# Second attention: the reciprocal root of the variance moved from GpSimd to ScalarE and VectorE

## The chip, the cores and the metric

The kernel runs on one core of one Trainium2 chip. The metric is the device time of one execution in microseconds. Three runs of the kernel before took 2791.02, 2793.45 and 2799.6 us; the median, 2793.45 us, is the time before.

## The reference, cut to what matters

The model has two layers over 32 batches of 112 rows with 256 numbers each. The change is in the second layer's attention. Its input is the first layer's output, of which one part (the routed experts' contribution) is still to be added to each row; the row is then normalised and becomes the query:

```python
def _layernorm(x, axis=-1, eps=1e-05):
    m = jnp.mean(x, axis=axis, keepdims=True)
    v = jnp.var(x, axis=axis, keepdims=True)
    return (x - m) / jnp.sqrt(v + eps)

x = x + jnp.tanh(g_ffn[0]) * _L0_ffn_ref(_layernorm(x, axis=-1), ...)      # top 8 of 64 experts
x = x + jnp.tanh(g_xattn[1]) * _L1_xattn_ref(_layernorm(x, axis=-1), ctx_1024, ..., 16)
x = x + jnp.tanh(g_ffn[1]) * _L1_ffn_ref(_layernorm(x, axis=-1), ...)
```

In `_L1_xattn_ref` each of 16 heads sees every 16th key of the context (23 keys a head, 368 in all). There are the products Q, K and V, scores, a softmax over the 23 keys, the values' product and the output product.

## The kernel before, in words

The program runs one stage after the other: the first attention, the first layer's shared and routed experts, the second attention (`strided_attention`, L1926), and the second layer's experts. Only the second attention is touched. It takes one batch (112 rows on 112 partitions) after the other, with four batches in flight at different ages. `pipeline_by_four` (L1915) calls each engine's `step(s, t, f, g)`: `g` is the youngest batch, whose rows are loaded and gathered, `f` the next (statistics, z, the q, k and v products), then `s` (scores, softmax), and `t` the oldest (values' product, output, store). Each engine has its instructions in one hand-written order and meets the others through semaphores alone:

- SP (L2022 to L2048) loads row numbers (L2028), weights (L2029), rows (L2032) and keys (L2038) of batch g. The load of row numbers waits for the additions of the batch before the last.
- GpSimd (L2050 to L2076) gathers the eight experts' rows of batch g by indirect DMA (L2060), four, then makes the reciprocal root for batch f: epsilon is added to the variance (L2070), the sum is raised to the power -0.5 (L2072), and then it issues the other four gathers.
- VectorE (L2129 to L2210) adds gathered rows to x (L2147; the last three of batch f, then L2152 and L2156 for its mean and variance `mv`), takes the scores' maxima and subtracts them for batch s (L2164, L2168), then waits for `rstd` of batch f and makes `shift` = -mean x rstd (L2174), masks k (L2180), normalises batch t's output (L2186, L2190), adds two gathered rows of g, masks v (L2200), adds the output product to x (L2205), and adds three more gathered rows of g.
- ScalarE (L2078 to L2127) copies batch t's transposed probabilities (pT, L2098), makes batch s's exponential (L2101), z = x * rstd + shift for batch f (L2106), copies its transpose (L2110), adds biases to o and q (L2090), and issues the store of batch t (L2123). Ahead of the loop it makes the gate's tanh (L2085). Its functions need tables; the loads of them (ACT_TABLE_LOAD) are nowhere in the source, the build places them by itself.
- TensorE (L2212 to L2288) transposes the probabilities (L2232), makes scores (L2240), k (L2248), the values' product (L2257), three quarters of v (L2222), then waits for z and transposes it (L2265), transposes o (L2270), and makes the rest of v, q (L2277) and the output product (L2285, L2286).

So the ring of a batch is: variance (L2156), root (L2070, L2072), shift (L2174), z (L2106), its transpose (L2265), q (L2277), the output product (L2285, L2286), its addition (L2205), the additions of the next batch's gathered rows (L2147), and the next variance.

The reciprocal root before, on GpSimd:

```python
wait_apart(pool, mv_done, f.count(1, 1), pool_passed)
nc.gpsimd.tensor_scalar(var_eps[:, :], mv[:, 1:2], LN_EPS, None, ADD).then_inc(eps_done, 1)
pool.wait_ge(eps_done, f.count(1, 1))
nc.gpsimd.tensor_tensor(rstd[:, :], var_eps[:, :], half[:, :], ALU.pow).then_inc(rstd_done, 1)
```

Of the kernel before, what the change touches and what calls it, by code (L numbers as in the profile page):

```python
# [8 lines left out]
ALU = mybir.AluOpType  # L9
ACT = mybir.ActivationFunctionType  # L10
AX = mybir.AxisListType
LN_EPS = 1e-5
SUB, MUL, ADD = ALU.subtract, ALU.mult, ALU.add
# [49 lines left out]
def wait_apart(eng, sem, value, passed):  # L63


    eng.wait_ge(sem, value)
    eng.sem_inc(passed, 1)
# [11 lines left out]
def make_identity(nc, pool, ident, sem):  # L79
    nc.gpsimd.memset(ident[:, :], 0.0).then_inc(sem, 1)  # L80
    pool.wait_ge(sem, 1)
    nc.gpsimd.affine_select(out=ident[:, :], in_=ident[:, :], compare_op=ALU.not_equal, fill=1.0,
                            base=0, pattern=[[-1, 128]], channel_multiplier=1).then_inc(sem, 1)
# [1831 lines left out]
def pipeline_by_four(eng, nb, step):  # L1915

    for s in range(-2, 2):
        step(*(Step(0, s + k) if 0 <= s + k < nb else None for k in (0, -1, 1, 2)))
    with eng.Fori(0, (nb - 4) // 4) as i:
        for off in range(2, 6):  # L1920
            step(Step(i, off), Step(i, off - 1), Step(i, off + 1), Step(i, off + 2))
    for s in range(nb - 2, nb + 1):
        step(*(Step(0, s + k) if 0 <= s + k < nb else None for k in (0, -1, 1, 2)))


def strided_attention(nc, x, ys, slots, weights, ctx_T, gate_in, WqT, WkT, WvT, WoT, biasT, bo, key_mask, value_mask, x_out):  # L1926


    NB, Q, D = x.shape
    H = 16  # L1930
    DH = D // H
    TOP = slots.shape[2]
# [13 lines left out]
    with ExitStack() as st:  # L1946
        def sb(name, shape, dt=F32):
            return st.enter_context(nc.sbuf_tensor(name, shape, dt))

        def sem(name):  # L1950
            return nc.alloc_semaphore(name)
# [3 lines left out]
        bias = sb("c_bias", [128, 3 * CC])  # L1955
# [3 lines left out]
        kmask = sb("c_key_mask", [128, HALF])  # L1959
        vmask = sb("c_value_mask", [CK, OW])  # L1960
        ident = sb("c_ident", [128, 128])
        half = sb("c_half", [Q, 1])
        cT = [sb(f"c_cT{p}", [128, CC, KEYS]) for p in range(2)]
        x_in = [sb(f"c_x_in{p}", [Q, D]) for p in range(4)]
        slot_now = [sb(f"c_slot{p}", [Q, TOP], U32) for p in range(2)]
# [1 line left out]
        got = [[sb(f"c_got{p}_{k}", [Q, D]) for k in range(TOP)] for p in range(2)]  # L1967
        stats = sb("c_stats", [Q, 6])
        mv = sb("c_mv", [Q, 2])
        var_eps = sb("c_var_eps", [Q, 1])  # L1970
        rstd = sb("c_rstd", [Q, 1])
        shift = sb("c_shift", [Q, 1])
        z = sb("c_z", [Q, D])
# [12 lines left out]
        w_in, small_in, ident_ok, gate_ok, heads_ok = (  # L1986
            sem(n) for n in ("c_w_in", "c_small_in", "c_ident_ok", "c_gate_ok", "c_heads_ok"))
# [1 line left out]
        x_in_in, stored = ([sem(f"c_{n}{p}") for p in range(4)] for n in ("x_in_in", "stored"))  # L1989
        arrived = [[sem(f"c_arrived{p}_{k}") for k in range(TOP)] for p in range(2)]  # L1990
        added = sem("c_added")
        stats_done, mv_done, eps_done, rstd_done, shift_done, z_done = (
            sem("c_" + n) for n in ("stats_done", "mv_done", "eps_done", "rstd_done", "shift_done", "z_done"))
        zT_mm, zT_done, k_mm, k_done, q_mm, q_done, v_mm, v_done = (
            sem("c_" + n) for n in ("zT_mm", "zT_done", "k_mm", "k_done", "q_mm", "q_done", "v_mm", "v_done"))
        s_mm, peak_done, e32_done, exp_done = (sem("c_" + n) for n in ("s_mm", "peak_done", "e32_done", "exp_done"))
# [3 lines left out]
        pool_passed, dve_passed = sem("c_pool_passed"), sem("c_dve_passed")  # L2000
# [49 lines left out]
        @block.gpsimd  # L2050
        def _(pool):
            make_identity(nc, pool, ident, ident_ok)
            nc.gpsimd.memset(ones[:, :], 1.0).then_inc(ident_ok, 1)
            nc.gpsimd.memset(half[:, :], -0.5).then_inc(ident_ok, 1)
            pool.wait_ge(ident_ok, 4)

            def gather(g, start, stop):
                p = g.parity
                for k in range(start, stop):
                    nc.gpsimd.indirect_dma_start(out=got[p][k][:, :], out_offset=None, in_=ys,  # L2060
                                                 in_offset=bass.IndirectOffsetOnAxis(ap=slot_now[p][:, k:k + 1], axis=0)
                                                 ).then_inc(arrived[p][k], 16)

            def step(s, t, f, g):
                if g is not None:
                    wait_apart(pool, slot_in[g.parity], g.uses(2, 1), pool_passed)
                    gather(g, 0, 4)
                if f is not None:
                    wait_apart(pool, mv_done, f.count(1, 1), pool_passed)
                    nc.gpsimd.tensor_scalar(var_eps[:, :], mv[:, 1:2], LN_EPS, None, ADD).then_inc(eps_done, 1)  # L2070
                    pool.wait_ge(eps_done, f.count(1, 1))
                    nc.gpsimd.tensor_tensor(rstd[:, :], var_eps[:, :], half[:, :], ALU.pow).then_inc(rstd_done, 1)  # L2072
                if g is not None:
                    gather(g, 4, TOP)

            pipeline_by_four(pool, NB, step)  # L2076

        @block.scalar  # L2078
        def _(act):
            small = [(gate, gate_in.partition_broadcast(Q)), (bo_row, bo.unsqueeze(0)), (bias, biasT), (kmask, key_mask),  # L2080
                     (vmask, value_mask)]
            for dst, src in small:
                act.dma_start(dst[:], src).then_inc(small_in, 16)
            act.wait_ge(small_in, 16 * len(small))
            nc.scalar.activation(gate[:, :], gate[:, :], ACT.Tanh).then_inc(gate_ok, 1)  # L2085

            def biased(dst, src, first_bias):
                for c in range(CC):
                    cols = slice(c * Q, (c + 1) * Q)
                    last = nc.scalar.activation(dst[:, cols], src[:, cols], ACT.Identity, bias=bias[:, first_bias + c:first_bias + c + 1])  # L2090
                return last

            def step(s, t, f, g):
                if t is not None:
                    act.wait_ge(pT_mm, t.count(1, 1))
                    if not t.first(1):
                        act.wait_ge(o_mm, t.count(1))
                    nc.scalar.activation(pT[:, :], pT_ps, ACT.Copy).then_inc(pT_done, 1)  # L2098
                if s is not None:
                    act.wait_ge(e32_done, s.count(1, 1))  # L2100
                    nc.scalar.activation(e32[:, :], e32[:, :], ACT.Exp, scale=SCALE).then_inc(exp_done, 1)  # L2101
                if f is not None:
                    act.wait_ge(shift_done, f.count(1, 1))
                    if not f.first(1):
                        act.wait_ge(zT_mm, f.count(1))
                    nc.scalar.activation(z[:, :], x_in[f.off % 4][:, :], ACT.Identity, bias=shift[:, 0:1], scale=rstd[:, 0:1]).then_inc(z_done, 1)  # L2106
                    act.wait_ge(zT_mm, f.count(1, 1))
                    if not f.first(1):
                        act.wait_ge(q_mm, f.count(1))
                    nc.scalar.activation(zT[:, :], zT_ps, ACT.Copy).then_inc(zT_done, 1)  # L2110
                if t is not None:
                    act.wait_ge(oT_mm, t.count(1, 1))
                    if not t.first(1):
                        act.wait_ge(out_mm, t.count(1))
                    biased(oT, oT_ps, 2 * CC).then_inc(oT_done, 1)
                if f is not None:
                    act.wait_ge(q_mm, f.count(1, 1))
                    if not f.first(1):
                        act.wait_ge(s_mm, f.count(1))
                    biased(qT, q_ps, 0).then_inc(q_done, 1)  # L2120
                if t is not None:
                    act.wait_ge(out_done, t.count(1, 1))
                    act.dma_start(rows_of(x_out[at(t), :, :]), x_in[t.off % 4][:, :]).then_inc(stored[t.off % 4], 16)  # L2123

            pipeline_by_four(act, NB, step)
            for p in range(4):
                act.wait_ge(stored[p], 16 * (NB // 4))  # L2127

        @block.vector  # L2129
        def _(dve):  # L2130
# [27 lines left out]
            def step(s, t, f, g):  # L2158
# [9 lines left out]
                    nc.vector.tensor_tensor(heads(e32[:, :]), heads(s_ps), peak[:, :].unsqueeze(2).broadcast_to([Q, H, PER]), SUB  # L2168
                                            ).then_inc(e32_done, 1)
                if f is not None:  # L2170
                    dve.wait_ge(rstd_done, f.count(1, 1))
                    if not f.first(1):
                        dve.wait_ge(z_done, f.count(1))
                    nc.vector.scalar_tensor_tensor(out=shift[:, :], in0=mv[:, 0:1], scalar=-1.0, in1=rstd[:, :], op0=MUL, op1=MUL  # L2174
                                                   ).then_inc(shift_done, 1)
                    dve.wait_ge(k_mm, f.count(1, 1))
                    if not f.first(1):
                        dve.wait_ge(s_mm, f.count(1))
                    for o in range(CC):
                        last = nc.vector.scalar_tensor_tensor(out=kT[:, o, :], in0=k_ps[:, o * HALF:(o + 1) * HALF],  # L2180
                                                              scalar=bias[:, CC + o:CC + o + 1], in1=kmask[:, :], op0=ADD, op1=MUL)
                    last.then_inc(k_done, 1)
# [19 lines left out]
                if t is not None:  # L2202
# [3 lines left out]
                                                   op0=MUL, op1=ADD).then_inc(out_done, 1)  # L2206
# [413 lines left out]
```

## Time and profile before

| | |
|---|---|
| median of three runs | 2793.45 us |
| the profiled execution, its own time | 2795.61 us |
| its span | 2793.9 us |
| mean granted clock of TensorE | 0.939 |
| busy: PE, DVE, POOL, ACT | 2428.7, 1941.8, 1515.3, 1161.5 us |
| second attention, 32 starts of shift (L2174) | from 2036.6 to 2405.4 us |
| GpSimd's power (L2072), one column | 0.57 us, 32 times |

A time such as 2189.08 is in microseconds from the span's start. A timeline row gives start, duration, engine, line, operation and tiles; brackets at its end give the idle time of the engine ahead of it and what released it. In windows PEclk is the granted TensorE clock as a share of 2.4 GHz. The line of an instruction is that of kernel.py before; after the change lines from L1962 on lie a little lower or higher.

### The profile page before, as it was taken

How to read it: one execution, taken by the hardware profiler on the slowest of the kernel's cores; microseconds unless marked ns; L12 is line 12 of the kernel's file. 1: busy time of each engine (PE TensorE's matmuls, PEld its weight loads, DVE VectorE, ACT ScalarE, POOL GpSimd, SP SyncE). 2: the span in 40 equal slices, each digit the busy share in tenths (PEclk: the TensorE clock that was granted, in tenths of full speed). 3: DMA queues.
4: the chain of work that ended last, by engine and by line, in shares of the span. 5: the costliest groups of instructions: out<-in, count | busy, mean ns of one | idle time of the engine just before them, and what ended most of it. 6: DMA issues, size and time to landing. Idle time of an engine off the chain costs nothing. (4 is left out here: it accounts for less than half of the span.)

```text
span 2793.9 us, 53477 instructions
## 1 busy us (share of the span) xinstructions
PE 2428.7 (87%) x15863; PEld 2194.9 (79%) x15863; DVE 1941.8 (70%) x5074; ACT 1161.5 (42%) x2503; POOL 1515.3 (54%) x1447
## 2 busy tenths in 40 slices
PE   4799999999999999995787899999778878669998
PEld 4699888888888888884676789988667666548887
DVE  3677888888888888884858855555456666555555
ACT  2344444444444444442224567677522222133332
POOL 0433455444555555544328988888777777323333
PEclk8899999999999999997999999999877787689999
DMA  2001111111111111115477799999744444300001
GB/s 83 24 22 30 45 45 49 55 54 54 57 57 49 52 52 57 53 46 169 132 238 239 258 314 321 320 315 319 252 132 123 128 132 128 104 23 12 12 10 53
DMA packets 251189, 322.77 MB, mean 116 GB/s; under 512 B 47308, under 2 KB 199208, under 8 KB 251080
## 3 DMA queue, kind: packets, MB, share of 16 engines
q1 hardware_dynamic: 216434, 254.48, 28.5%
q0 software_dynamic: 24576, 58.75, 6.9%
q10 hardware_dynamic: 10070, 8.17, 1.0%
q8 instruction: 57, 0.93, 0.1%
q14 instruction: 52, 0.43, 0.1%
HBM read 206.67 MB, written 114.64 MB: 115 GB/s over the span
## 5 line engine op out<-in xcount | busy, mean ns | idle before, releaser
L618 ACT ACTIVATE probs<-score_ps,nmax 128x487 f32<-128x487 f32 x224 | 149.7, 668 | 533.4 <-DVE nmax L732 533.4
L2414 POOL TENSOR_TENSOR r_w_lo<-r_w_raw,r_w_hi 128x768 fp32r<-128x768 f32 x176 | 325.4, 1849 | 69.4 <-ACT r_w_hi L2433 66.9
L540 POOL DMA_INDIRECT slots_in<-z_now,e_slot x256 | 251.0, 980 | 94.8 <-issue 83.6
L2060 POOL DMA_INDIRECT c_got<-slots_out,c_slot x256 | 252.1, 985 | 76.5 <-issue 68.6
L2472 DVE TENSOR_TENSOR r_xT_lo<-r_turn_ps,r_xT_hi 128x512 fp32r<-128x512 f32 x176 | 121.4, 690 | 160.8 <-ACT r_xT_hi L2428 160.8
L74 PE MATMUL fill_ps<-pT_hi,xn_hi 125*128 125x448 f32 (+1 forms) x512 | 191.6, 374 | 26.5 <-ACT e_odds L608 14.0
L74 PE MATMUL r_up_ps<-r_xT_hi,r_w_hi 128*128 128x256 f32 x704 | 200.8, 285 | 1.4 <-DVE r_xT_lo L2472 1.3
L75 PE MATMUL r_up_ps<-r_xT_lo,r_w_hi 128*128 128x256 f32 x704 | 199.7, 284 | 0.0
L76 PE MATMUL r_up_ps<-r_xT_hi,r_w_lo 128*128 128x256 f32 x704 | 199.6, 284 | 0.0
L1700 POOL TENSOR_TENSOR L_h_lo<-L_h,L_h_hi 128x512 fp32r<-128x512 f32 x70 | 90.7, 1296 | 192.1 <-ACT L_h_hi L1734 192.1
L74 PE MATMUL score_ps<-xT_hi,qk_hi 128*128 128x488 f32 x448 | 191.1, 427 | 0.0
L76 PE MATMUL fill_ps<-pT_hi,xn_lo 125*128 125x448 f32 (+1 forms) x512 | 186.9, 365 | 0.0
L75 PE MATMUL fill_ps<-pT_lo,xn_hi 125*128 125x448 f32 (+1 forms) x512 | 186.8, 365 | 0.0
L2433 ACT ACTIVATE r_w_hi<-r_w_raw 128x768 fp32r<-128x768 f32 x176 | 148.0, 841 | 62.8 <-DMA r_w_raw<-in_L_ffn_packed 61.6
L76 PE MATMUL score_ps<-xT_hi,qk_lo 128*128 128x488 f32 x448 | 173.7, 388 | 0.0
L75 PE MATMUL score_ps<-xT_lo,qk_hi 128*128 128x488 f32 x448 | 173.3, 387 | 0.0
L748 DVE TENSOR_TENSOR pT_lo<-turn_ps,pT_hi 125x512 fp32r<-125x512 f32 x224 | 152.9, 683 | 23.9 <-ACT pT_hi L611 23.3
L2418 POOL TENSOR_TENSOR r_h_lo<-r_h,r_h_hi 128x256 fp32r<-128x256 f32 x176 | 160.3, 911 | 8.3 <-ACT r_h_hi L2442 8.3
L74 PE MATMUL r_down_ps<-r_w_hi,r_h_hi 128*128 128x256 f32 x352 | 115.5, 328 | 54.8 <-POOL r_h_lo L2418 53.9
L743 DVE TENSOR_SCALAR probs<-probs,rinv 128x487 f32<-128x487 f32 x224 | 156.7, 700 | 8.1 <-DVE rinv L738 0.2
L979 PE MATMUL turn_ps<-ident_a,probs 128*125 128x128 f32 x896 | 138.2, 277 | 23.8 <-DVE probs L743 23.8
L1751 DVE SCALAR_TENSOR_TENSOR X<-L_down_ps,L_weight,X 128x256 f32<-128x256 f32 x280 | 116.2, 478 | 51.7 <-PE L_down_ps L76 51.7
(369 smaller groups left out, 8299.6 us busy)
## 6 DMA issues: line engine op xcount, KB each, us to landing
r_w_raw<-in_L_ffn_packed SPq DMA_DIRECT2D x176, 384.0 KB, 4.8
r_rows<-slots_in SPq DMA_DIRECT2D x176, 256.0 KB, 4.4
slots_out<-r_y SPq DMA_DIRECT2D x176, 256.0 KB, 4.8
slots_in<-s_zeros SPq DMA_DIRECT2D x64, 256.0 KB, 2.1
ctx_raw<-in_ctx SPq DMA_DIRECT2D x32, 375.0 KB
c_cT<-in_ctx_T SPq DMA_DIRECT2D x32, 368.0 KB, 3.4
slots_in<-z_now,e_slot POOLq DMA_INDIRECT x256, 2.5
c_got<-slots_out,c_slot POOLq DMA_INDIRECT x256, 2.7
```

The lines of the kernel that those rows point to most:

```text
L74: nc.tensor.matmul(out, lh, rh, start=start, stop=False)
L75: nc.tensor.matmul(out, lh, rl, start=False, stop=False)
L76: return nc.tensor.matmul(out, ll, rh, start=False, stop=stop)
L540: nc.gpsimd.indirect_dma_start(out=xs, out_offset=bass.IndirectOffsetOnAxis(ap=slot[:, p, k:k + 1], axis=0), in_=z_now[p][:, :], in_offset ...
L618: nc.scalar.activation(probs[n][:, :], score_ps[:, n, 0:KEYS], ACT.Exp, bias=nmax[:, n:n + 1], accum_out=rowsum[:, n:n + 1]).then_inc(exp_ ...
L743: nc.vector.tensor_scalar(probs[n][:, :], probs[n][:, :], rinv[:, n:n + 1], None, MUL).then_inc(probs_done, 1)
L748: nc.vector.tensor_tensor(dst[1], src, dst[0].bitcast(F32), SUB).then_inc(done, 1)
L979: last = nc.tensor.transpose(turn_ps[0:MP, n, k * 128:(k + 1) * 128], probs[n][:, kc_col[k]:kc_col[k] + MP], ident[:, :])
L2060: nc.gpsimd.indirect_dma_start(out=got[p][k][:, :], out_offset=None, in_=ys, in_offset=bass.IndirectOffsetOnAxis(ap=slot_now[p][:, k:k + 1 ...
L2414: nc.gpsimd.tensor_tensor(lo[:, :], buf(w_raw, d)[:, :], hi[:, :].bitcast(F32), SUB).then_inc(w_done, 1)
L2418: nc.gpsimd.tensor_tensor(lo[:, :], buf(h32, b)[:, :], hi[:, :].bitcast(F32), SUB).then_inc(h_done, 1)
L2433: nc.scalar.activation(buf(w, d)[0][:, :], buf(w_raw, d)[:, :], ACT.Copy).then_inc(w_hi_done, 1)
```

## The change

The root is no longer made on GpSimd, which issues its eight gathers in one row. ScalarE takes the logarithm of variance plus epsilon (epsilon as a bias pointer) and the exponential of -0.5 times that, which gives a first root; it does so between the pT copy and the exponential of batch s. VectorE then makes one Newton step in three dependent instructions, r (1.5 - 0.5 (v + eps) r r), ahead of shift.

```diff
-        half = sb("c_half", [Q, 1])
+        eps = sb("c_eps", [Q, 1])
+        log_var, near_rstd, scaled_var, miss = (sb("c_" + n, [Q, 1]) for n in ("log_var", "near_rstd", "scaled_var", "miss"))
...
-        var_eps = sb("c_var_eps", [Q, 1])
...
-            nc.gpsimd.memset(half[:, :], -0.5).then_inc(ident_ok, 1)
+            nc.gpsimd.memset(eps[:, :], LN_EPS).then_inc(ident_ok, 1)
...
                 if g is not None:
                     wait_apart(pool, slot_in[g.parity], g.uses(2, 1), pool_passed)
-                    gather(g, 0, 4)
-                if f is not None:
-                    wait_apart(pool, mv_done, f.count(1, 1), pool_passed)
-                    nc.gpsimd.tensor_scalar(var_eps[:, :], mv[:, 1:2], LN_EPS, None, ADD).then_inc(eps_done, 1)
-                    pool.wait_ge(eps_done, f.count(1, 1))
-                    nc.gpsimd.tensor_tensor(rstd[:, :], var_eps[:, :], half[:, :], ALU.pow).then_inc(rstd_done, 1)
-                if g is not None:
-                    gather(g, 4, TOP)
+                    gather(g, 0, TOP)
...
                     nc.scalar.activation(pT[:, :], pT_ps, ACT.Copy).then_inc(pT_done, 1)
+                if f is not None:
+                    act.wait_ge(mv_done, f.count(1, 1))
+                    nc.scalar.activation(log_var[:, :], mv[:, 1:2], ACT.Ln, bias=eps[:, 0:1]).then_inc(log_done, 1)
+                    act.wait_ge(log_done, f.count(1, 1))
+                    if not f.first(1):
+                        act.wait_ge(rstd_done, f.count(1))
+                    nc.scalar.activation(near_rstd[:, :], log_var[:, :], ACT.Exp, scale=-0.5).then_inc(near_done, 1)
                 if s is not None:
...
                 if f is not None:
-                    dve.wait_ge(rstd_done, f.count(1, 1))
+                    dve.wait_ge(near_done, f.count(1, 1))
                     if not f.first(1):
                         dve.wait_ge(z_done, f.count(1))
+                    nc.vector.scalar_tensor_tensor(out=scaled_var[:, :], in0=mv[:, 1:2], scalar=LN_EPS, in1=near_rstd[:, :], op0=ADD, op1=MUL
+                                                   ).then_inc(root_step, 1)
+                    dve.wait_ge(root_step, f.count(2, 1))
+                    nc.vector.scalar_tensor_tensor(out=miss[:, :], in0=scaled_var[:, :], scalar=-0.5, in1=near_rstd[:, :], op0=MUL, op1=MUL
+                                                   ).then_inc(root_step, 1)
+                    dve.wait_ge(root_step, f.count(2, 2))
+                    nc.vector.scalar_tensor_tensor(out=rstd[:, :], in0=miss[:, :], scalar=1.5, in1=near_rstd[:, :], op0=ADD, op1=MUL
+                                                   ).then_inc(rstd_done, 1)
+                    dve.wait_ge(rstd_done, f.count(1, 1))
                     nc.vector.scalar_tensor_tensor(out=shift[:, :], in0=mv[:, 0:1], scalar=-1.0, in1=rstd[:, :], op0=MUL, op1=MUL
                                                    ).then_inc(shift_done, 1)
```

## Rows read from the trace of the kernel before

**Rows 1.** Windows: the second attention's 32 batches, and a part of them.

```profile
2036.50:2405.50 369.00, 299.34 (x1769) 253.57 (x1770) 232.52 (x584) 96.80 (x244) 265.64 (x307) 0.79 0.43 126
...
2252.00:2310.00 58.00, 43.08 (x291) 36.84 (x292) 38.75 (x99) 16.71 (x42) 44.83 (x52) 0.89 0.46 135
```

The columns of rows 1 and 5 are the stretch, its length, the busy time (and instructions) of PE, PEld, DVE, ACT and POOL, the granted clock, the DMA share and GB/s.

**Rows 2.** Timeline of a batch in which GpSimd was in a gather.

```profile
2180.31 0.16 DVE L2174 SCALAR_TENSOR_TENSOR c_shift<-c_mv,c_rstd 112x1 f32<-112x1 f32 x1
...
2189.08 0.18 DVE L2156 BATCH_NORM_AGGREGATE c_mv<-c_stats 112x2 f32<-112x6 f32 x1 [0.15 <-DVE c_stats L2152]
...
2189.58 0.94 POOL L2060 DMA_INDIRECT c_got<-slots_out,c_slot  x1 [0.30 <-DVE c_mv L2156]
...
2190.55 0.24 POOL L2070 TENSOR_SCALAR c_var_eps<-c_mv 112x1 f32<-112x1 f32 x1
2190.88 0.57 POOL L2072 TENSOR_TENSOR c_rstd<-c_var_eps,c_half 112x1 f32<-112x1 f32 x1
2191.48 0.16 DVE L2174 SCALAR_TENSOR_TENSOR c_shift<-c_mv,c_rstd 112x1 f32<-112x1 f32 x1 [1.22 <-POOL c_rstd L2072]
```

**Rows 3.** Timeline of the batch after it, in which GpSimd waited.

```profile
2199.90 0.54 ACT L2098 ACTIVATE c_pT<-c_ps 92x448 f32<-92x448 f32 x1 [3.30 <-PE c_ps L2232]
...
2202.93 0.18 DVE L2156 BATCH_NORM_AGGREGATE c_mv<-c_stats 112x2 f32<-112x6 f32 x1 [0.15 <-DVE c_stats L2152]
...
2203.31 0.23 POOL L2070 TENSOR_SCALAR c_var_eps<-c_mv 112x1 f32<-112x1 f32 x1 [1.56 <-DVE c_mv L2156]
...
2203.57 0.54 DVE L2168 TENSOR_TENSOR c_e<-c_ps,c_peak 112x368 f32<-112x368 f32 x1
...
2204.23 0.16 DVE L2174 SCALAR_TENSOR_TENSOR c_shift<-c_mv,c_rstd 112x1 f32<-112x1 f32 x1
```

**Rows 4.** Lines L2070 (its wait) and L2174 (itself, its wait): us, times.

```profile
  DVE c_mv L2156: 29.5, 17
...
L2174 DVE SCALAR_TENSOR_TENSOR c_shift<-c_mv,c_rstd x32: 159/160/161, 2036.6 to 2405.4; 112x1 f32<-112x1 f32 x32
...
  POOL c_rstd L2072: 19.0, 15
```

**Rows 5.** Windows: TensorE's work and clock through the same two batches.

```profile
2182.00:2189.00 7.00, 7.00 (x56) 6.14 (x55) 4.71 (x11) 1.83 (x6) 5.48 (x6) 1.00 0.39 107
2189.00:2191.50 2.50, 0.05 (x1) 0.00 (x0) 1.16 (x4) 0.51 (x1) 2.02 (x4) 1.00 0.91 287
2192.30:2201.50 9.20, 9.15 (x33) 7.23 (x34) 4.41 (x12) 2.10 (x6) 7.07 (x8) 0.50 0.34 94
...
2204.40:2205.10 0.70, 0.08 (x1) 0.00 (x0) 0.70 (x3) 0.70 (x2) 0.70 (x1) 1.00 0.53 152
```

**Rows 6.** Groups of ScalarE: all table loads, and two small activations.

```profile
L2090 ACT ACTIVATE c_qT<-c_ps,c_bias 128x112 f32<-128x112 f32 x64 | 19.2, 351 | 41.8 <-PE c_ps L2277 41.8
...
L288 ACT ACT_TABLE_LOAD x1 | 1.3, 1283 | 10.1 <-issue 10.1
L1298 ACT ACT_TABLE_LOAD x1 | 1.3, 1283 | 0.0
L2101 ACT ACT_TABLE_LOAD x1 | 1.3, 1283 | 0.0
L1730 ACT ACT_TABLE_LOAD x1 | 1.3, 1283 | 0.0
...
L2085 ACT ACTIVATE c_gate<-c_gate 112x1 f32<-112x1 f32 x1 | 0.2, 203 | 14.7 <-DMA c_value_mask<-in_L_value_mask 14.7
```

**Rows 7.** Timeline of two table loads and the activations that they serve.

```profile
1313.69 1.28 ACT L1298 ACT_TABLE_LOAD   x1
1315.17 0.60 ACT L1298 ACTIVATE s_gated<-s_gate_ps 128x512 f32<-128x512 f32 x1 [0.20 <-PE s_gate_ps L76]
...
2041.21 1.28 ACT L2101 ACT_TABLE_LOAD   x1
...
2045.73 0.51 ACT L2101 ACTIVATE c_e<-c_e 112x368 f32<-112x368 f32 x1 [3.24 <-DVE c_e L2168]
```

More of the change, by code:

```diff
@@ L1991, in strided_attention @@
         added = sem("c_added")
-        stats_done, mv_done, eps_done, rstd_done, shift_done, z_done = (
-            sem("c_" + n) for n in ("stats_done", "mv_done", "eps_done", "rstd_done", "shift_done", "z_done"))
+        stats_done, mv_done, log_done, near_done, root_step, rstd_done, shift_done, z_done = (
+            sem("c_" + n) for n in ("stats_done", "mv_done", "log_done", "near_done", "root_step", "rstd_done", "shift_done", "z_done"))
         zT_mm, zT_done, k_mm, k_done, q_mm, q_done, v_mm, v_done = (
```

## The prediction

> **What bounds the kernel now.** I read the busy slices on the page first, to find the stage, then its stretch by windows, then the timeline of two neighbouring batches, then the two lines of the root by their waits, and last everything on ScalarE that concerns its tables. The second attention runs its 32 batches from 2036.5 to 2405.5 us, and no engine is full there: PE is busy 299 of 369 us, DVE 233, POOL 266, ACT only 97 [rows 1]. With no full engine the stage must be bound by a ring of waits, so the reader should look for the ring.
>
> It runs through the root. Take the time from the end of L2156 (the variance is known) to the start of L2174 (shift, the first user of the root), and call it the root's latency. Everything that follows shift (z, its transpose, the q product, the output product, the addition of the gathered rows, the next statistics) leads to the next L2156, and L2156 to the next root. In one batch L2156 ends at 2189.26, but POOL is in a gather that began at 2189.58 behind another one; it reaches the epsilon step only at 2190.55, the power ends at 2191.45, shift starts at 2191.48: latency 2.22 us, of which DVE stands idle 1.22 [rows 2]. In the next batch L2156 ends at 2203.11, POOL was waiting for it, the epsilon step starts 0.20 later and shift at 2204.23: latency 1.12 us, and DVE has just finished L2168 (2204.11), so it loses almost nothing [rows 3]. The waits count the two kinds: 17 batches in which POOL waited for the variance, 15 in which DVE waited for POOL [rows 4]. So GpSimd's gathers hold the root up in 15 batches of 32, by 1.10 us.
>
> The other part of a batch, from shift to the next end of L2156, is 2189.26 - 2180.31 = 8.95 us in the first and 2203.11 - 2191.48 = 11.63 us in the second [rows 2, 3]. The same instructions run in both; the granted clock is 1.00 (2.4 GHz) in the one and 0.50 (1.2 GHz) in the other [rows 5]. The 32 starts of shift lie between 2036.6 and 2405.4, a mean period of 11.90 us [rows 4]; with a mean latency of (17 x 1.12 + 15 x 2.22) / 32 = 1.64 the mean of this second part is 10.26 us, about midway, so the two kinds are about equally many.
>
> **The change, part by part.**
>
> *GpSimd loses two instructions.* POOL's two steps with their waits took from 2190.55 to 2191.45. The gathers that stood around them are now in one row, and POOL has slack: busy 266 us of 369 [rows 1], less 32 x (0.23 + 0.57). It waits for row numbers that SP loads, and SP waits for the additions, which run as before; no DMA is moved on SP's queue, and the gathers themselves only come earlier. What is gained is not POOL's time but the 1.10 us of delay in 15 batches, and it is counted in the new latency below. DVE's queue now waits for ScalarE where it waited for POOL, with kT, the normalising of o and the additions behind it, so the whole ring shifts by whatever the latency changes.
>
> *ScalarE gets a logarithm and an exponential of one column.* A one-column activation without a pointer takes 203 ns, one of 112 columns with a bias pointer 351 ns [rows 6]; the logarithm (one column, a bias pointer) lies between, I take 0.28, the exponential 0.20. ACT is idle there: the pT copy ends at 2200.44 and the variance comes at 2203.11 [rows 3].
>
> *Table loads.* This is the term that decides. The whole trace has four loads, of 1283 ns each, at L288, L1298, L2101 and L1730 [rows 6]. Each is directly ahead of the first activation whose function is not in the set at hand. The tanh of this stage (L2085) ran with no load, after the Silu stages, and the exponential of L2101 then took a load of its own, at 2041.21, inside the pipeline's filling [rows 6, 7]: the program does not look ahead, as a set good for tanh and exponential both could have been taken at the tanh (L288 loads one for a tanh, and the exponentials of the first attention follow it without another). I therefore expect the logarithm to bring in a set chosen for the logarithm alone, and the exponential right behind it to bring its own back: two loads a batch, 64 in all less the one that is there now. The price of a shared set, no load at all in a batch, is the lower bound; two loads the upper. I take the upper, since on-demand loading is what the rows show.
>
> Against it speaks the Trainium skill, "ScalarE: Activation LUTs", section on table sets: a logarithm followed by an exponential needs one load, since one set holds both. No row here has a logarithm, so the trace neither confirms nor refutes that such a set is the one taken. By it the sum would be that of the shared-set rival below.
>
> *Which of the two lies on the path.* The load of L2101 started at 2041.21, while its activation waited until 2045.73 for DVE [rows 7]: a load runs ahead of the wait of the activation that it serves. So the logarithm's load follows the pT copy (2200.44 to 2201.72), done 1.4 us before the variance comes [rows 3]; hidden, and if that cover is gone it costs 1.28 us a batch. The exponential's load can only start when the logarithm is through, on the path in full. After L1298's load ends (1314.97) the activation starts 0.20 us later, and that gap waits for PE [rows 7]; so a load costs its 1.28 us and at most 0.2 more.
>
> The Trainium skill, same page, section on what a table load costs, adds a drain of 1.38 us, 2.66 us for a switch. By that the latency would be 1.38 longer and the sum 44 us more; the gap of 0.20 behind L1298's load does not agree.
>
> *VectorE gets three dependent steps* of one column ahead of shift. Shift itself, the same form, takes 160 ns [rows 4]. The step from one to the next is 0.03 at the least (power to shift, 2191.45 to 2191.48) and 0.15 at the most (the idle time ahead of L2156) [rows 2, 3]; I take 0.20 a step, 0.60 for three, with bounds 0.5 and 0.93.
>
> *New latency:* 0.04 to ScalarE, 0.28 logarithm, 0.03, 1.28 load, 0.03, 0.20 exponential, 0.04 to DVE, 0.60: 2.50 us (bounds 2.3 and 3.0). L2164 and L2168, which DVE does meanwhile, end 1.00 us after the variance and do not matter. Against 1.12 that is +1.38 in 17 batches, 23.5 us; against 2.22, +0.28 in 15 batches, 4.2 us. Together +27.7 us.
>
> *The second part of a batch at TensorE's clock.* After a batch at 1.00 PE did 0.05 us of work from 2189.0 to 2191.5 and took z's transpose up at 2192.3, a gap of 3.3 us, and the clock went to 0.50 and stayed there until past 2201.5; after a batch at 0.50 the clock had risen, and a gap of only some 0.7 us (2204.4 to 2205.1) left it at 1.00 [rows 5]. With the new latency the first gap becomes 3.6 us, the short one about 2.1 us. No row shows a gap of 2.1, so I bound it: at best the mix gets as good as from 2252 to 2310, with a clock of 0.89 against the stage's 0.79 [rows 1], which on the line between 11.63 us at 0.50 and 8.95 at 1.00 is 31 x 0.10 x 5.4 = 17 us less; at worst all stay at 0.50, 31 x (11.63 - 10.26) = 42 us more. The gap is about midway between one that kept the clock and one that lost it, so I let half of these batches lose it: then two batches of three are slow instead of about half, and the mean is (2 x 11.63 + 8.95) / 3 = 10.74, 0.48 more, +15 us.
>
> *Sum:* 27.7 + 15 = +42 us on the profiled execution's own 2795.6, which lies 2.2 over the median shown; against the median, 2835 us. A difference under 0.3% (8 us) could not be told from none here.
>
> **The rivals.**
>
> *A. One set serves both functions* (not slower). For it speaks the skill's rule; against it the loading on demand. Then the exponential is through 0.04 + 0.28 + 0.03 + 0.20 = 0.55 after the variance, DVE is free at 1.00, and the latency is 1.04 + 0.60 = 1.64: +0.52 in 17 batches, -0.58 in 15, together +0.1 us; with the clock's best case 17 less. 2777 to 2795, likeliest 2794. It decides as soon as the load count in the stage stays at one.
>
> *B. The clock stays at half speed* after the longer gaps: 27.7 + 42 = +70, 2863 us. For it: the long idle times that come ahead of each fall. Against: a full stretch of work raised it again in every pair.
>
> *C. A second 1.3 us lies on the path*, as the logarithm's load stands behind its wait, or as a drain belongs to each switch: 32 x 1.28 = 41 more, 2876 us. Against it both pairs in [rows 7].
>
> **How the numbers follow.** Two loads, one hidden: 0.66. A: 0.12. B: 0.12. C: 0.06. Something else, 0.04. The forecast's own bounds are 27.7 - 17 - 6 = +5 (2798) and near B. The range runs from 2806 to 2878: it takes in the forecast's case but for its lowest end, B and C, together a little over 0.8; A is left out. Faster by over 0.3% only in a part of A, 0.04; within 0.3% the rest of A and a little of the forecast's low end, 0.09; slower 0.87.
>
> **What would show it.** In the changed profile: table loads, 32 with the logarithm's line and 32 with the near root's (wrong if there are one or two: then A); each of the first kind ended before the variance, each of the second directly behind the logarithm; latency 2.5 us in all batches alike, with no more of the 1.12 and 2.22; the idle time ahead of the first new DVE step about 1.5 us a batch, released by ACT; GpSimd nowhere waited for; the shift-to-variance parts still 8.9 and 11.6 us but with more of the second kind, and a mean clock in the stage around 0.7. The forecast is wrong in its mechanism if the stage grows with the latency unchanged, and in size if that part of a batch changes for another reason than the clock.

## The result, and the profile after

The kernel after took 2847.7 us (median of four runs, 2845.3 to 2850.4) against 2793.8 before: a ratio of 1.019, 95% interval 1.0177 to 1.0203: slower by about 1.9%. The prediction was 2835, with a range from 2806 to 2878.

ScalarE's groups in the profile after (columns as in [rows 6]) show the table loads:

```profile
L2094 ACT ACT_TABLE_LOAD x32 | 41.1, 1283 | 0.6
L2098 ACT ACT_TABLE_LOAD x32 | 41.1, 1283 | 1.1
...
L2094 ACT ACTIVATE c_log_var<-c_mv,c_eps 112x1 f32<-112x1 f32 x32 | 9.4, 294 | 53.8 <-DVE c_mv L2156 53.8
L2098 ACT ACTIVATE c_near_rstd<-c_log_var 112x1 f32<-112x1 f32 x32 | 6.5, 203 | 0.4
```

Two loads in every batch, 64 in the stage, one with the logarithm and one with the exponential. The timeline of one batch answers to [rows 2, 3]:

```profile
2247.56 0.54 ACT L2091 ACTIVATE c_pT<-c_ps 92x448 f32<-92x448 f32 x1 [2.77 <-PE c_ps L2241]
2248.12 1.28 ACT L2094 ACT_TABLE_LOAD   x1
...
2250.59 0.18 DVE L2156 BATCH_NORM_AGGREGATE c_mv<-c_stats 112x2 f32<-112x6 f32 x1 [0.15 <-DVE c_stats L2152]
...
2250.81 0.29 ACT L2094 ACTIVATE c_log_var<-c_mv,c_eps 112x1 f32<-112x1 f32 x1 [1.41 <-DVE c_mv L2156]
2251.12 1.28 ACT L2098 ACT_TABLE_LOAD   x1
2251.24 0.54 DVE L2168 TENSOR_TENSOR c_e<-c_ps,c_peak 112x368 f32<-112x368 f32 x1
2252.42 0.20 ACT L2098 ACTIVATE c_near_rstd<-c_log_var 112x1 f32<-112x1 f32 x1
...
2252.65 0.16 DVE L2174 SCALAR_TENSOR_TENSOR c_scaled_var<-c_mv,c_near_rstd 112x1 f32<-112x1 f32 x1 [0.88 <-ACT c_near_rstd L2098]
2252.85 0.16 DVE L2177 SCALAR_TENSOR_TENSOR c_miss<-c_scaled_var,c_near_rstd 112x1 f32<-112x1 f32 x1
2253.04 0.16 DVE L2180 SCALAR_TENSOR_TENSOR c_rstd<-c_miss,c_near_rstd 112x1 f32<-112x1 f32 x1
2253.23 0.16 DVE L2183 SCALAR_TENSOR_TENSOR c_shift<-c_mv,c_rstd 112x1 f32<-112x1 f32 x1
```

The logarithm's load is over at 2249.40, 1.37 us before the variance is there (2250.77); ACT then waits for it 1.41. The exponential's load starts 0.02 us behind the logarithm, and from the variance (2250.77) to shift it is 2.46 us. Over the 32 batches, this latency lies between 2.45 and 2.54, mean 2.48; before, it was 1.12 in 17 batches and near 2.2 in most others, mean 1.64. That is 32 x 0.84 = 27 us.

Windows of the whole stage after (first to last start of shift), and of one batch (columns as in [rows 1]), answer to [rows 1, 5]:

```profile
2042.60:2457.90 415.30, 305.80 (x1770) 254.87 (x1770) 247.84 (x677) 189.05 (x367) 233.31 (x243) 0.75 0.38 111
...
2250.60:2253.90 3.30, 0.00 (x0) 0.00 (x0) 2.29 (x9) 2.65 (x5) 0.19 (x1) 0.79 0.58 198
2254.10:2258.90 4.80, 4.79 (x20) 3.98 (x20) 1.83 (x5) 1.56 (x5) 3.74 (x4) 0.50 0.25 72
2260.00:2264.00 4.00, 4.00 (x37) 4.00 (x36) 3.71 (x8) 1.82 (x2) 3.09 (x4) 1.00 0.43 121
```

How long TensorE stands still stands in the row of z's transpose (before, L2265):

```profile
2254.08 0.64 PE L2274 MATMUL c_ps<-c_ident,c_z 112*128 112x112 f32 x2 [3.51 <-ACT c_z L2106]
```

From the third batch on it stands still for 3.5 to 3.8 us in every batch, the clock falls to 0.50 (1.2 GHz) within that gap, and is back at 1.00 before the batch is through. From shift to the next variance it is therefore neither 8.95 nor 11.63 us as before, but 11.08 to 11.25 in every batch from the third on. The sum of these 31 parts is 338.5 us against 318.9, 20 us more, though the first two are short (6.9 and 7.9).

So the stage, from the first to the last shift, took 415.3 us against 368.9, 46.4 more: 26.8 of latency and 19.6 of the parts. Ahead of the first shift 0.9 was lost, and from the last shift to the end of the program 2.3: the last batches' products come later there too (the transposes of L2232 start 6.8 us after the last shift instead of 4.6). The other 5.1 us of the two spans' difference lie ahead of the stage, which starts with this load:

```profile
2022.57 0.37 SPq L2028 DMA_DIRECT2D c_slot<-row_slots_out  x1
```

Before, it started at 2017.44, and in the profiles of all kernels of this case between 2015.28 and 2022.84; the lowest is that of after_fill7, which has the change too. The instructions ahead of it are the same in all, so this is taken as the scatter of single executions.

### The profile page after: what moved, and what is told of

It reads as the page before. It is cut to its first block and busy times, and to the rows that moved or that the text cites. A ratio compares the mean times of both kernels' runs of the same rounds, so it can differ in the third digit from the quotient of the medians.

```text
span 2848.6 us, 53656 instructions
## 1 busy us (share of the span) xinstructions
PE 2439.6 (86%) x15863; PEld 2199.6 (77%) x15863; DVE 1958.2 (69%) x5170; ACT 1255.7 (44%) x2630; POOL 1483.3 (52%) x1383
## 5 line engine op out<-in xcount | busy, mean ns | idle before, releaser
L2060 POOL DMA_INDIRECT c_got<-slots_out,c_slot x256 | 246.1, 961 | 172.6 <-DMA c_slot<-row_slots_out 102.4
```

## The experiments

All are timed against the kernel before on the same chip (2796.1 to 2797.3 us there). "Latency" is always from the end of the variance to the start of shift, "part" from shift to the next variance.

**oneset.** ScalarE's tables are loaded in named sets of several functions. Here one set with both functions is loaded once:

```diff
             nc.scalar.activation(gate[:, :], gate[:, :], ACT.Tanh).then_inc(gate_ok, 1)
+            nc.scalar.preload_act_table_set("natural_log_exp_and_others")
```

> One set of tables that has the logarithm and the exponential is loaded once ahead of the loop; nothing else differs from the kernel after. Theory: the exponential's load of 1.28 us is on the path of every batch, the logarithm's is hidden. Then no load remains in the loop and the root's latency (end of the variance, L2156, to the start of shift) falls from 2.48 to 1.64 us: the three steps start when DVE is through with L2168, 1.00 us after the variance. 32 x 0.84 = 27 us less from that; the part from shift to variance, 11.15 us after the change, goes back to some mean between 9.9 and 10.6 as the gaps of TensorE shorten, 17 to 39 us less. Total 2782 to 2804 us. Rival (the loads lie in ACT's idle time, and what costs is the root's way over two engines and DVE's steps): latency stays at 2.2 or more, total over 2835.

Measured 2795.7 us, ratio 0.9998 (0.9988 to 1.0007): the time of before. No load is left in the loop; outside it there are two more, the named one ahead of it and one for a tanh (L1527) behind it. One batch reads:

```profile
2126.46 0.18 DVE L2157 BATCH_NORM_AGGREGATE c_mv<-c_stats 112x2 f32<-112x6 f32 x1 [0.15 <-DVE c_stats L2153]
...
2126.68 0.29 ACT L2095 ACTIVATE c_log_var<-c_mv,c_eps 112x1 f32<-112x1 f32 x1 [2.70 <-DVE c_mv L2157]
2127.00 0.20 ACT L2099 ACTIVATE c_near_rstd<-c_log_var 112x1 f32<-112x1 f32 x1
2127.10 0.54 DVE L2169 TENSOR_TENSOR c_e<-c_ps,c_peak 112x368 f32<-112x368 f32 x1
2127.56 0.15 DVE L2175 SCALAR_TENSOR_TENSOR c_scaled_var<-c_mv,c_near_rstd 112x1 f32<-112x1 f32 x1
...
2128.13 0.16 DVE L2184 SCALAR_TENSOR_TENSOR c_shift<-c_mv,c_rstd 112x1 f32<-112x1 f32 x1
```

The near root is there at 2127.20 and waits for VectorE, which takes the first step up at 2127.56: latency 1.49, mean 1.50 (1.64 was expected; DVE's steps overlap L2169 a little). The part is 8.9 or 11.7 again, alternating, mean 10.34. So the loads were the whole of the loss, the clock's share included; without them the change is worth nothing either way. In sums over the stage, the latencies are 4.3 us shorter than before and the parts 1.7 us longer.

**reload_ahead and reload_path.** As oneset, with one load more in each batch, ahead of the logarithm (reload_ahead, the first added line) or right behind it (reload_path, the second):

```diff
+                    nc.scalar.preload_act_table_set("natural_log_exp_and_others")
                     act.wait_ge(mv_done, f.count(1, 1))
                     nc.scalar.activation(log_var[:, :], mv[:, 1:2], ACT.Ln, bias=eps[:, 0:1]).then_inc(log_done, 1)
+                    nc.scalar.preload_act_table_set("natural_log_exp_and_others")
                     act.wait_ge(log_done, f.count(1, 1))
```

> As oneset, but the same set is loaded again in every batch directly ahead of the logarithm. Theory: the load runs between the pT copy and the variance and is over before the variance comes; latency and time as oneset within 4 us, with 32 loads of 1283 ns in the trace. Rival (any load costs its 1.28 us): latency 2.9, total 41 us or more over oneset.

> As oneset, but the same set is loaded again in every batch directly behind the logarithm. Theory: this load is on the path; the near root is through 0.04 + 0.29 + 0.03 + 1.28 + 0.20 + 0.04 = 1.88 after the variance, latency 2.46, all batches as after the change, total 2843 to 2852 us. Rival (a load of a set that is already there costs nothing, or the switch and not the place matters): as oneset.

Measured 2796.3 us (ratio 1.0002, 0.9993 to 1.0012) and 2843.1 us (1.017, 1.0153 to 1.0187). The same 1283 ns, 31 or 32 times, cost nothing in one place and 47 us in the other. First reload_ahead, where the latency stays at 1.50, then reload_path, each by its group of loads and by timeline:

```profile
L2094 ACT ACT_TABLE_LOAD x31 | 39.8, 1283 | 0.5
...
2221.27 1.28 ACT L2094 ACT_TABLE_LOAD   x1
...
2223.97 0.29 ACT L2096 ACTIVATE c_log_var<-c_mv,c_eps 112x1 f32<-112x1 f32 x1 [1.42 <-DVE c_mv L2158]
```

```profile
L2096 ACT ACT_TABLE_LOAD x32 | 41.1, 1283 | 0.6
...
2217.01 0.18 DVE L2158 BATCH_NORM_AGGREGATE c_mv<-c_stats 112x2 f32<-112x6 f32 x1 [0.15 <-DVE c_stats L2154]
...
2217.54 1.28 ACT L2096 ACT_TABLE_LOAD   x1
...
2218.83 0.20 ACT L2100 ACTIVATE c_near_rstd<-c_log_var 112x1 f32<-112x1 f32 x1
...
2219.65 0.16 DVE L2185 SCALAR_TENSOR_TENSOR c_shift<-c_mv,c_rstd 112x1 f32<-112x1 f32 x1
```

With one load on the path the latency is 2.46 in all batches, as after the change. The stage took 414.2 us against 367.6 in oneset: 46.6 us more for loads that last 41 us together. They lengthened the latency by 0.96 us a batch (the rest of each was hidden beside L2164 and L2168), 30 us in all, and the parts by 17 us, the clock again.

**after_fill7.** Added work for TensorE in its gap, the products of the kernel after unchanged:

```diff
                     values(f, 0, 3)
+                    for n in range(7):
+                        nc.tensor.matmul(ps[:, 7, 0:D], ident[:, :], wq[:, 0, :], start=True, stop=True)
                     pe.wait_ge(z_done, f.count(1, 1))
```

> The kernel after, and TensorE makes seven products of 128x128 by 128x256 into an unused bank in every batch between the first three quarters of v and its wait for z (work that is added, nothing is left out). They take some 3.0 us at the full clock in a gap of 3.7. Theory: the gap without work is what brings the clock to 0.50 in every batch; filled, the clock stays at 1.00, the part from shift to variance falls from 11.15 to 8.9 us in nearly all batches, latency stays 2.48: 29 x 2.25 = 65 us less, total about 2783 us. Rival (the part from shift to variance is 11.15 for another reason, such as the later gathers or DVE's order): it stays at 11.15 or grows, total 2847 or more.

Measured 2782.4 us, ratio 0.9953 (0.9937 to 0.997): 0.5% under the kernel before, with the two loads and a latency of 2.48 still there. The part is 8.91 to 9.08 in every batch from the third on, and the stage's window reads:

```profile
2034.30:2386.80 352.50, 329.24 (x2203) 279.18 (x2204) 245.39 (x677) 188.95 (x367) 231.13 (x244) 1.00 0.45 131
```

Granted clock 1.00 instead of 0.75. TensorE's gap ahead of z is down to some 0.5 us. This tells the two halves of the ring apart: 31 x 2.48 = 77 us of latency, 276 of parts. Of the 62.8 us between the two stages (415.3 and 352.5) all are parts, more than the 27 us that the change's latency costs.

**before_fill5 and oneset_fill5.** The same added products, five of them, in the kernel before and in oneset.

> The kernel before with the same five added products. Theory: the clock stays at 1.00 and the part from shift to variance is 8.95 us, but GpSimd with eight gathers and the root in between is then never done early (8 x 1.24 + 1.1 us), so every batch has the latency of about 2.2 and the period is 11.1 to 11.2 us: stage 346 against 369 us, total 2768 to 2776 us. Here moving the root away from GpSimd would pay. Rival (the clock was not what made the slow batches before): total within 5 us of before.

> Both at once: one set of tables loaded ahead of the loop, and five products of 128x128 by 128x256 (added work, about 2.1 us) in TensorE's gap ahead of z. Theory: clock 1.00, so 8.95 us from shift to variance in nearly all batches, and a latency of 1.50: period 10.45, a stage of 31 x 10.45 = 324 us against 369 before; total 2748 to 2758 us. Rival (GpSimd's eight gathers of 1.24 us with their wait for row numbers, 9.9 us and more, become the bound, or the added work delays z): period 11 or more, total 2768 or more.

Measured 2774.0 us (ratio 0.991, 0.9891 to 0.9929) and 2753.4 us (0.9841, 0.9825 to 0.9858). Here the idea behind the change shows its worth: with the clock held up (0.97 and 0.99 in the two stages), GpSimd is late with the root in most batches of the kernel before: the latency is about 2.2 in 17 of 32, the mean 2.04, the stage 345.5 us, and VectorE's waits for the root add up to 33.2 us, against 19.0 in [rows 4]. With the root off GpSimd and no load, the latency is 1.50 and the stage 324.1 us. That is 21 us, 15.5 of latency and 5.8 of parts. Without the added products nothing of it was left: behind a slow part GpSimd waits for the variance, with a latency of 1.12 [rows 3], and there the new way, with 1.50, is the longer one. oneset_fill5 is the fastest version that was run.

**before_split2.** In the kernel before, the root stands behind two gathers instead of four.

```diff
-                    gather(g, 0, 4)
+                    gather(g, 0, 2)
...
-                    gather(g, 4, TOP)
+                    gather(g, 2, TOP)
```

> The kernel before with the root behind two gathers instead of four (six gathers follow). Theory: GpSimd reaches the root 2.5 us earlier, waits for the variance in nearly all batches, and the latency of 2.22 becomes 1.12 in most of the 15 batches that have it: up to 15 us less, if the mix of clocks stays; total 2778 to 2790 us. Rival (the delay only moves, since the gathers behind the root then come late for the additions, or the clock's mix takes it back): total 2791 to 2800.

Measured 2812.4 us, ratio 1.0048 (1.0032 to 1.0065). The latency did fall to 1.12 in all 32 batches, as the theory said, yet the part rose to a mean of 11.30, and the time is above both forecasts. VectorE's additions name the cause. First their wait for gathered rows in the kernel before (us, times), then their group and one late addition in before_split2:

```profile
  DMA c_got<-slots_out,c_slot: 10.8, 7
```

```profile
L2147 DVE SCALAR_TENSOR_TENSOR c_x_in<-c_got,c_weight,c_x_in 112x256 f32<-112x256 f32 x256 | 124.1, 485 | 43.6 <-DMA c_got<-slots_out,c_slot 37.3
...
2205.95 0.48 DVE L2147 SCALAR_TENSOR_TENSOR c_x_in<-c_got,c_weight,c_x_in 112x256 f32<-112x256 f32 x1 [1.02 <-DMA c_got<-slots_out,c_slot]
```

Before, they waited 10.8 us for gathers; now 37.3. The theory's gain came (16.7 us in the sum of latencies) and the rival's loss was larger (31 in the parts, of which these waits are 26; the other 5 are not traced): with six gathers behind the root, rows land late for 39 of the 256 additions instead of 7. In the batch whose variance comes at 2207, the last three additions waited 0.39, 0.80 and 1.02 us for their rows. So GpSimd's delay was not free to be moved, only to be removed.

**no_newton.** The kernel after without its three VectorE steps.

> The kernel after without the Newton step: the first root from logarithm and exponential is used as it is, so three instructions of VectorE a batch are left out. Theory: they stand on the path with 0.58 us, latency 1.90 instead of 2.48: 18.6 us less; the part from shift to variance stays near 11.1 or becomes mixed, up to 15 us less more. Total 2812 to 2830 us. Rival (DVE's steps are hidden and the loads alone count): total 2843 or more.

Measured 2822.7 us, ratio 1.0091 (1.0073 to 1.0109): 25 us under the kernel after (26.8 in the stage), latency 1.89 (0.58 less, 18.7 us in 32 batches), part 10.64 on average (8.7 us less in all). The three small steps stand on the path with their full length.

```profile
2213.09 0.20 ACT L2098 ACTIVATE c_near_rstd<-c_log_var 112x1 f32<-112x1 f32 x1
...
2213.33 0.16 DVE L2174 SCALAR_TENSOR_TENSOR c_shift<-c_mv,c_near_rstd 112x1 f32<-112x1 f32 x1 [0.88 <-ACT c_near_rstd L2098]
```

**early_fill5.** oneset_fill5 with the root's steps and shift ahead of the subtraction (L2168 of before) on VectorE, and z ahead of batch s's exponential on ScalarE.

> As oneset_fill5, with the root's three steps and shift ahead of L2168 instead of behind it on VectorE, and z ahead of batch s's exponential on ScalarE. Theory: with one set the near root is there 0.58 us after the variance, and what stands ahead of the steps is DVE's own pair L2164 and L2168, to 0.95; with L2168 behind them the latency falls from 1.50 to about 1.2, and as the clock stays at 1.00 the whole difference is seen: 31 x 0.3 = 9 us less than oneset_fill5, 2742 to 2749 us. Rival (kT and the normalising of o, now behind L2168, take the path, or GpSimd's 9.9 us a batch become the bound): 2752 or more.

Measured 2757.4 us, ratio 0.9853 (0.9837 to 0.9869): the latency fell to 1.20 as expected, but the part rose from 8.94 to 9.41, so nothing was won; the stage is 4.9 us longer than in oneset_fill5. TensorE now waits for the normalised o, which stands behind the moved subtraction of 0.54 us:

```profile
2220.99 0.16 DVE L2179 SCALAR_TENSOR_TENSOR c_shift<-c_mv,c_rstd 112x1 f32<-112x1 f32 x1
...
2222.93 0.41 PE L2284 MATMUL c_ps<-c_ident,c_o 112*128 112x112 f32 x2 [0.67 <-DVE c_o L2202]
```

From shift to that transpose it is 1.94 us here and was 1.49 in oneset_fill5. The rival named this wait.

## Why the prediction held, and where it was off

*The ring and its two parts.* The stage is the sum of latencies and parts by their definition; what the runs add is that a change of the latency (reload_path, no_newton) or of the clock (after_fill7) comes out in the time. In before_split2 and early_fill5 a new wait grew inside the part, and each is named by its row.

*The table loads.* Two a batch, taken on need and with a set for the logarithm that did not serve the exponential: shown by the 64 loads. The build took another set for the logarithm until the common one was loaded by name. The Trainium skill's rule ("ScalarE: Activation LUTs", section on table sets) that one set holds both and one load is enough is true of the set, as oneset shows, whose loop has no load; it is not what the kernel after got. So rival A was not the kernel's way and yet its price was near: 2794 forecast for it, 2795.7 measured, though with a latency of 1.50 in place of 1.64.

*Which load is on the path.* The exponential's alone; reload_ahead and reload_path show both halves of this. On this path nothing but the load was found between the two activations: the exponential starts 0.02 us after its load ends (2251.12 + 1.28 against 2252.42), and the load 0.02 after the logarithm. Rival C is out. The Trainium skill (same page, section on what a table load costs) adds a drain of 1.38 us to a switch; these 0.02 us do not agree with it.

*The latency.* 2.50 forecast, 2.48 measured; +27.7 us forecast, +27 measured. Inside it the steps took 0.19 each instead of 0.20. One of the signs named beforehand was wrong here: I wrote that DVE would wait about 1.5 us ahead of the first new step, and it waits 0.9, as the forecast's own terms give (2.50 less 1.00 for L2164 and L2168, less 0.60 for the steps).

*The clock.* The step that was mis-sized, and its mechanism was only half right. The forecast had gaps of 3.6 and 2.1 us in turn, let half of the shorter ones lose the clock, gave two slow batches of three at 11.63 us, +15 us. Measured are +20 in the parts and +2 behind the last shift. And it is no mix, against the sign named beforehand (parts of 8.9 and 11.6): from the third batch on all gaps are 3.5 to 3.8 us and none is near 2.1, the clock falls in every batch and rises again inside it, so all parts are alike at 11.15. That the time came near all the same is in part luck, as 11.15 lies close to the 10.74 of the forecast's mix. Nor did the half have to be assumed: the kernel before has seven gaps between 2.2 and 2.5 us, with parts of 9.02 to 11.76 behind them, 10.2 on average. after_fill7 shows that the gap is the cause: filled, the fall is gone. Rival B (the clock at half throughout) did not come: the clock was back at 1.00 inside each batch, and 0.75 on average.

*The rest of the miss.* 2847.7 against 2835 is 12.7 us: 7 of the clock, 0.9 ahead of the first shift, 0.7 because the forecast's terms add up to 42.7 and it went on with 42, less 0.9 of the latency, and some 5 that lie ahead of the stage in the profiled execution, in code that the change does not touch. Why the medians keep this distance is not shown; reload_path, whose stage is only 1.1 us shorter than that of the kernel after, had a median 4.6 us lower.

## What to carry to other kernels

Count the table loads of ScalarE in the profile before and after adding a function, and if two functions alternate, load by name a set that has both; here a load was free in idle time ahead of a wait, while between two dependent activations it lengthened the latency by 0.96 us of its 1.28, and the clock came on top. In a ring of waits a saving is read from the ring's own latency, with what each reordering puts behind it: two of the experiments had the latency they aimed at and lost it in the other part. And where TensorE idles once a batch, look at its granted clock behind each gap before counting what a shorter or longer wait is worth.

## What I had not expected of the hardware

That work nobody uses can make a kernel faster: seven products of 128x128 by 128x256 a batch, whose results are dropped, took 65 us off the kernel after (2847.7 to 2782.4; 62.8 in the stage), since TensorE then stayed at 2.4 GHz. That the clock stayed low through 4.8 us of uninterrupted work (2254.1 to 2258.9 at 0.50), in every batch, so that the batch behind a gap of 3.5 us takes 2.2 us longer than with the gap filled. And that a reload of the set already in place takes the same 1283 ns as a switch.
